# Ten of a layer's 17 position portions and a value product in four parts move into the first half steps of the next attention

### What does this kernel compute?

```python
x = x + L0_attn(layernorm(x))   # 16 heads of 8, relative positions (Transformer-XL shift)
x = x + L0_ffn(layernorm(x))    # one-head attention, then 8 experts of width 512, all computed and weighed by gates
x = x + L1_attn(layernorm(x))   # 16 heads of 64, rotary positions, causal
x = x + L1_ffn(layernorm(x))    # routed: expert 7 alone, weighed by its router probability

# L0_attn: position scores, then the shift that makes them relative
pos = einsum('bihd,jhd->bhij', q + v_bias, p)
attn = softmax((content + relative_shift(pos)) * scale)
# L1_ffn
probs = softmax(xf @ Wr.T)
h = gelu(xf @ W1[7] + b1[7], approximate=False)
y = (h @ W2[7] + b2[7]) * probs[:, 7:8]
```

### What was edited?

Of the 17 portions of "ln" four stay ahead of the norm's turn; three ("lx", one copied by ScalarE, two by VectorE) come right after the turn, where VectorE's two stand ahead of the low half of layer 1's input; ten ("r0" to "r9") go one each into the half steps of steps -6 to -2. `routed_down` is cut in four parts, one in each of the first four half steps. The bias and the result of the routed layer come one step later on VectorE. The products of the values use two banks and not four, since banks 6 and 7 are now used by portions for longer. The order of the row buffers changes for heads 10 to 13.

```diff
-SLOT = (0, 1, 2, 3) * 3 + (2, 3, 0, 1)
+SLOT = (0, 1, 2, 3) * 2 + (0, 1, 3, 2, 3, 2, 0, 1)
...
-VALUES = (3, 5, 6, 7)
+VALUES = (3, 5)
...
+DOWN = (0, 1, 2, 3)
+RAMP = 10
...
-    ("ln", "AAAAAAAAAAAAAAAAA", RING_M),
+    ("ln", "AAAA", RING_M),
+    ("lx", "ADD", RING_M),
+    ("r0", "A", RING_M),
...
+    ("r9", "A", RING_M),
...
-        def routed_down(pe, b):
-            pe.wait_ge(*after(b, "d_gelu_act", 3))
-            for i in range(NB):
-                for c in range(NF):
-                    last = pe.matmul(bank(1)[:, blk(i)], hm[c][:, blk(i)], k["d_w2"][:, c, :], start=c == 0, stop=c == NF - 1)
+        def routed_down(pe, b, i):
+            if i == 0:
+                pe.wait_ge(*after(b, "d_gelu_act", 3))
+            for c in range(NF):
+                last = pe.matmul(bank(1)[:, blk(i)], hm[c][:, blk(i)], k["d_w2"][:, c, :], start=c == 0, stop=c == NF - 1)
             last.then_inc(sem["d_down_pe"], 1)
...  ScalarE
                     fill("ln")
                     copy_xt(2)
+                    fill("lx")
...
                         if -5 < s_ <= -1:
                             c_v(2 * s_ + 8)
+                        if 2 * r < RAMP:
+                            fill("r%d" % (2 * r))
+                            fill("r%d" % (2 * r + 1))
...  VectorE
+                    fill("lx")
                     x_low(1)
...
-                        if b and s_ == -5:
+                        if b and s_ == -4:
                             routed_probability(dve, b - 1)
                             routed_bias(dve, b - 1)
-                        if b and s_ == -4:
+                        if b and s_ == -3:
                             routed_result(dve, b - 1)
...  TensorE
                 def c_v(w):
 
-                    if w in (2, 3):
-                        emptied(VALUES[w])
-                    if w >= 4:
-                        pe.wait_ge(*after(b, "c_v_dve" if w % 2 else "c_v_act", (w - 4) // 2))
+                    if w >= 2:
+                        pe.wait_ge(*after(b, "c_v_dve" if w % 2 else "c_v_act", (w - 2) // 2))
...
-                    if h < 0 and b:
+                    if h == 0 and b:
                         pe.wait_ge(*after(b - 1, "d_y_dve", 1))
...
                     fill("ln")
                     transposes(0, xn, "xt_pe", norm=4)
+                    fill("lx")
                     pe.wait_ge(*after(b, "xh_act", 1))
-                    if b:
-                        routed_down(pe, b - 1)
                     pe.wait_ge(*after(b, "xl_dve", 1))
                     for s_ in range(-6, CH + 4):
...
+                        if 2 * r < RAMP:
+                            fill("r%d" % (2 * r))
+                        if b and 2 * r in DOWN:
+                            routed_down(pe, b - 1, DOWN.index(2 * r))
                         if r < CH:
                             c_w(r, 1)
+                        if 2 * r < RAMP:
+                            fill("r%d" % (2 * r + 1))
+                        if b and 2 * r + 1 in DOWN:
+                            routed_down(pe, b - 1, DOWN.index(2 * r + 1))
                         if -5 < s_ < 0:
                             c_v(2 * s_ + 9)
```

More of the change, by code:

```diff
@@ L85 @@
     ("m7b", "D", RING_M),
-    ("ln", "AAAAAAAAAAAAAAAAA", RING_M),
+    ("ln", "AAAA", RING_M),
+    ("lx", "ADD", RING_M),
+    ("r0", "A", RING_M),
+    ("r1", "A", RING_M),
+    ("r2", "A", RING_M),
+    ("r3", "A", RING_M),
+    ("r4", "A", RING_M),
+    ("r5", "A", RING_M),
+    ("r6", "A", RING_M),
+    ("r7", "A", RING_M),
+    ("r8", "A", RING_M),
+    ("r9", "A", RING_M),
 )
@@ L189 @@
     "c_x_dve": 1, "d_stats": 4, "d_aggr": 4, "d_rstd": 2, "d_norm": 4, "d_xt_pe": 1, "d_xt_act": 1, "r_pe": 1, "r_dve": 4,
-    "r_exp_act": 1, "d_up_pe": 4, "d_gelu_act": 4, "d_down_pe": 1, "d_y_dve": 2, "d_x_dve": 3,
+    "r_exp_act": 1, "d_up_pe": 4, "d_gelu_act": 4, "d_down_pe": NB, "d_y_dve": 2, "d_x_dve": 3,
 }
@@ L656, in routed_gelu @@
             act.activation(hm[c], bank(HIDDEN[c]), ACT.Gelu, bias=k["d_b1"][:, c:c + 1]).then_inc(sem["d_gelu_act"], 1)
-        def routed_down(pe, b):
-            pe.wait_ge(*after(b, "d_gelu_act", 3))
-            for i in range(NB):
-                for c in range(NF):
-                    last = pe.matmul(bank(1)[:, blk(i)], hm[c][:, blk(i)], k["d_w2"][:, c, :], start=c == 0, stop=c == NF - 1)
+        def routed_down(pe, b, i):
[3 more added lines that the diff above has]
+                last = pe.matmul(bank(1)[:, blk(i)], hm[c][:, blk(i)], k["d_w2"][:, c, :], start=c == 0, stop=c == NF - 1)
             last.then_inc(sem["d_down_pe"], 1)
         def routed_bias(dve, b):
-            dve.wait_ge(*after(b, "d_down_pe", 0))
+            dve.wait_ge(*after(b, "d_down_pe", NB - 1))
             dve.tensor_tensor(ctxn[:], bank(1).rearrange("p (a d) -> p a d", a=NB), every_token("d_b2"), ALU.add
@@ L844, in c_v @@
                     act.wait_ge(*after(b, "c_v_pe", w))
-                    act.activation(v[:, w // 2, (w % 2) * S:(w % 2 + 1) * S], bank(VALUES[w % 4]), ACT.Copy
+                    act.activation(v[:, w // 2, (w % 2) * S:(w % 2 + 1) * S], bank(VALUES[w % 2]), ACT.Copy
                                    ).then_inc(sem["c_v_act"], 1)
@@ L1108, in c_v @@
                     dve.wait_ge(*after(b, "c_v_pe", w))
-                    dve.tensor_copy(v[:, w // 2, (w % 2) * S:(w % 2 + 1) * S], bank(VALUES[w % 4])).then_inc(sem["c_v_dve"], 1)
+                    dve.tensor_copy(v[:, w // 2, (w % 2) * S:(w % 2 + 1) * S], bank(VALUES[w % 2])).then_inc(sem["c_v_dve"], 1)
                 def c_turn(r, f):
@@ L1472, in c_v @@
                 def c_v(w):
-                    if w in (2, 3):
-                        emptied(VALUES[w])
-                    if w >= 4:
-                        pe.wait_ge(*after(b, "c_v_dve" if w % 2 else "c_v_act", (w - 4) // 2))
-                    three(bank(VALUES[w % 4]), (xh[:, blk(w // 2)], xl[:, blk(w // 2)]),
+                    if w >= 2:
+                        pe.wait_ge(*after(b, "c_v_dve" if w % 2 else "c_v_act", (w - 2) // 2))
+                    three(bank(VALUES[w % 2]), (xh[:, blk(w // 2)], xl[:, blk(w // 2)]),
                           half_pair("c_wv", slice((w % 2) * S, (w % 2 + 1) * S))).then_inc(sem["c_v_pe"], 1)
@@ L1540, in c_values @@
                 def c_values(c, j):
+                    if c == 0 and j == 0:
+                        emptied(6)
                     if j == 0:
@@ L1553, in c_project @@
                 def c_project(c):
+                    if c == 0:
+                        emptied(7)
                     pe.wait_ge(*after(b, "c_ct_act", c))
@@ L1725, in _ @@
                     routed_up(pe, B - 1, c)
-                routed_down(pe, B - 1)
+                for i in range(NB):
+                    routed_down(pe, B - 1, i)
 def split16(t):
```

### What did one profiled run look like?

One profiled execution on the slowest core, in us unless ns is written; L12 is line 12 of the kernel. 1 busy time (PEld: TensorE's weight loads), 2 busy tenths in 40 slices (PEclk: granted clock), 3 DMA queues, 4 the chain that ended last, 5 costly groups with the idle time before them and its releaser, 6 DMA issues.

```text
span 2738.6 us, 46677 instructions
## 1 busy us (share of the span) xinstructions
PE 2351.6 (86%) x16808; PEld 1412.6 (52%) x16808; DVE 1790.5 (65%) x4837; ACT 1769.1 (65%) x3549; POOL 722.0 (26%) x731
## 2 busy tenths in 40 slices
PE   2588988888988889889898898988988988988987
PEld 1244555455554556446555455555555555544654
DVE  3476576755867558766577666675586755865484
ACT  3376657755677557766477665775657765775664
POOL 2000263012620226102350035400262013610362
PEclk9589989988999999989898999998999989999999
DMA  4863302433043330433205321153403443042000
GB/s 162 331 204 149 148 35 99 152 154 154 5 143 128 159 134 33 158 139 135 101 32 190 150 111 81 67 184 135 174 5 113 138 173 139 1 170 78 1 5 5
DMA packets 101045, 319.98 MB, mean 117 GB/s; under 512 B 6984, under 2 KB 16848, under 8 KB 84176
## 3 DMA queue, kind: packets, MB, share of 16 engines
q1 hardware_dynamic: 100816, 317.01, 30.7%
HBM read 147.12 MB, written 169.87 MB: 116 GB/s over the span
## 4 chain that ended last, share of the span: by engine, by line
PE 60%; ACT 16%; DVE 12%; issue 7%; DMA 0%; POOL 0%; DVEq 0%; ACTq 0%
PE ps L1373 6%; PE ps L1458 6%; PE ps L1548 5%; PE ps L1460 5%; PE ps L1459 5%; PE ps L1498 5%; PE ps L1536 4%; PE ps L1386 4%; ACT v L787 3%; DVE ps L1019 3%; PE ps L511 2%; PE ps L506 2%; PE ps L461 2%; ACT pt L940 2%; PE ps L1359 2%
## 5 line engine op out<-in xcount | busy, mean ns | idle before, releaser
L787 ACT ACTIVATE v<-ps,mx 128x512 f32<-128x512 f32 x416 | 277.3, 691 | 92.4 <-DVE mx L1019 91.5
L1373 PE MATMUL ps<-k_ident,v 128*128 128x128 f32 x1664 | 253.1, 300 | 40.9 <-ACT v L787 16.1
L1373 PEld LDWEIGHTS ps<-k_ident,v 128*128 128x128 f32 x1664 | 201.1, 152 | 154.5 <-ACT v L787 56.5
L859 ACT ACTIVATE pt<-pt,mn 128x128 f32<-128x128 f32 (+3 forms) x512 | 279.7, 551 | 0.0
L744 POOL TENSOR_TENSOR pt<-pt 128x512 f16<-128x512 f32 x128 | 150.2, 1173 | 490.4 <-ACT pt L940 490.1
L1132 DVE CUSTOM_DVE_ANT_0 pt<-ps,k_mask_s 128x128 f32<-128x128 f32 (+3 forms) x512 | 236.9, 483 | 47.8 <-PE ps L1498 38.9
L1019 DVE CUSTOM_DVE_ANT_0 ps<-ps,work 128x512 f32<-128x512 f32 x352 | 235.0, 712 | 34.2 <-PE ps L1359 34.1
L723 POOL TENSOR_TENSOR work<-work 128x512 f32<-128x512 f32 x128 | 162.7, 1271 | 308.1 <-DVE work L1122 236.4
L1536 PE MATMUL ps<-k_ident,pt 128*128 128x128 f32 x1280 | 214.3, 283 | 31.4 <-ACT ext L873 31.4
L506 PE MATMUL ps<-pz,qv 32*128 32x128 f16 (+2 forms) x768 | 201.0, 297 | 35.2 <-DVE ext L529 10.2
L717 POOL TENSOR_SCALAR pt<-pt,inv 128x128 f32<-128x128 f32 (+1 forms) x256 | 198.0, 785 | 120.7 <-DVE inv L1141 120.0
(11 more groups left out here) (230 smaller groups left out, 5691.9 us busy)
## 6 DMA issues: line engine op xcount, KB each, us to landing
work<-spill SPq DMA_DIRECT2D x88, 1024.0 KB, 5.1
spill<-ext SPq DMA_DIRECT2D x64, 1280.0 KB, 4.5
spill<-v SPq DMA_DIRECT2D x32, 1280.0 KB, 4.5
spill<-work SPq DMA_DIRECT2D x32, 1280.0 KB, 4.6
ext<-spill SPq DMA_DIRECT2D x40, 1024.0 KB, 5.0
pt<-in_m_w SPq DMA_DIRECT2D x2, 2048.0 KB, 13.9
xin<-in_x SPq DMA_DIRECT2D x8, 256.0 KB, 2.7
out<-xo SPq DMA_DIRECT2D x8, 256.0 KB, 2.2
```

What stands on the lines that cost most here:

```text
L787: act.activation(score_rows(h)[:, i, :], bank((i + 2) % 4), ACT.Exp, bias=mx[:, h % 2, i, 0:1], scale=-1.0).then_inc(sem["a_exp_act"], 1)
L859: act.activation(p_, p_, ACT.Exp, bias=mn[:, h % 4, i:i + 1], scale=-1.0, accum_out=total[:, h % 4, i:i + 1]).then_inc(sem["c_exp_act"], 1)
L1373: last = pe.transpose(bank(4 + j % 2)[:, blk(i)], score_rows(h)[:, i, blk(j)], ident[:])
```

### How long did it take before?

| what | value |
|---|---|
| median of three runs | 2743.4 us |
| profiled execution, its own time | 2740.55 us |
| span of the profiled execution | 2738.6 us |
| TensorE busy | 2351.6 us (86%) |
| VectorE busy | 1790.5 us (65%) |
| ScalarE busy | 1769.1 us (65%) |
| GpSimd busy | 722.0 us (26%) |
| mean granted clock of TensorE | 0.916 of full |
| chain that ended last, by engine | TensorE 60%, ScalarE 16%, VectorE 12%, issue 7% |

### What did the forecast say?

It took 17 portions, paced by ScalarE's copies, and the value product in series to hold up layer 1's first product. Savings of 39 + 5 + 3 = 47 us gave 2697 us, between 2675 and 2727.

### Did it help?

The edit saved 1.6% of the run time.

The changed kernel takes 2699.11 us (middle of four runs, 2696.76 to 2700.16) against 2744.14 us before (2740.35 to 2745.05): a ratio of 0.9837, 95% interval 0.982 to 0.9854, or 45 us faster. The profiled execution has a span of 2697.8 us against 2738.6 us, which is 40.8 us; the one of the kernel before was the shortest of its four.

What follows compares the result with a forecast made beforehand.

Steps and rivals of the forecast that it cites:

- Removed, forecast 11.6 us a sequence: Ahead of layer 1's first product: portions and value product leave the series, saving 7.5 plus 4.1 us a sequence.
- forecast 7.5: Hidden layer's end to ScalarE's norm copy: 13 of 17 portions removed, 8.5 us, of which 7.5 kept.
- forecast 4.1: Norm copy to layer 1's first product: 7.2 us before, about 3.1 us after, saving 4.1 us.
- The value product's share of it: From norm copy to layer 1's first product: value product (6.52 us) leaves the series; the stretch saves 4.1 us.
- Added in the ramp, forecast 5.1 us: Layer 1's half steps: overruns of 1.6 and 1.2 us plus 2.3 us for low clock, per sequence.
- 1.6 for the work: First four half steps, holding portions and product parts: each overruns by 0.4 us, 1.6 us in all.
- 2.3 for the low clock: Ramp's beginning: no long busy stretch comes ahead, so it starts at low clock, costing 2.3 us more.
- forecast 1.2 as the portions' cost: The six half steps after the first four: each overruns by 0.2 us, 1.2 us in all.
- Six full sequences at 6.5 us each: Six sequences have the whole gain, 11.6 us removed less 5.1 added, 6.5 us each: 39 us.
- The first sequence, forecast 5 us: First sequence, which has no value product: about 5 us gained.
- The last sequence, forecast 3 us: Last sequence, which has no portions: about 3 us gained.
- The way to a slower kernel: Clock low through the ramp: products take twice as long, over 12 us a sequence, about 2755 us; slower given 0.07.

### Why was the prediction right, and where its terms were off?

**The outcome: 2699.1 us measured, 2697 us forecast.** The main cause is that 13 of 17 portions left the series ahead of the norm's turn, where ScalarE copied one after the other at about 0.65 us each while VectorE had nothing to do. With these portions moved and the value product left in one piece ahead of layer 1's first product, the kernel took 2697.1 us (ratio 0.9831, 0.9815 to 0.9846), the whole of the gain. With the product moved and the portions left where they were it took 2732.8 us; with neither moved and only the enablers of the change (bank and buffer order, later bias and result) 2751.1 us.

The forecast took 11.6 us off each of six full sequences ahead of the first rotary turn and put 5.1 us back in the ramp, the half steps up to the twelfth turn; the first sequence was to give 5 us and the last 3. Times below are of the fourth sequence where no other is named, and turns are counted from the end of layer 0's last sum.

**Removed, forecast 11.6 us a sequence: right.** The first rotary turn moved from 23.2 to 11.2 us, so 12.0 us (10.5 us in the fifth to seventh sequences, in which it had stood at 21.8 us). ScalarE's copy of the turned norm came 8.7 us earlier (forecast 7.5), and the stretch from it to the first turn became 3.3 us shorter (forecast 4.1).

**The value product's share of it was no gain.** The sum counted 4.1 us a sequence for taking the product out of the series, and 1.6 us plus a part of the low clock for what it costs in the half steps. The two cancel. With the product back in series it took 5.40 us and hid the three portions and VectorE's low half that otherwise stand alone; the fifth turn came at 20.6 us against 21.0 us in the full change. A half step leaves TensorE about 0.7 us while VectorE turns, and this holds a portion (the half steps stayed at 1.6 us with the portions alone) or most of a product part (turns 1 to 5: 7.6 us with the product alone, 6.4 with neither). It does not hold both: turns 1 to 5 took 9.8 us, and still 8.2 us at full clock.

**Added in the ramp, forecast 5.1 us: the size nearly right, its parts not.** Turns 1 to 12 took 26.9 us instead of 22.4, so 4.5 us. In the first four half steps 2.4 us were added where 3.9 us were forecast (1.6 for the work, 2.3 for the low clock). The forecast left out that the change takes the routed bias out of these steps, which alone gives 1.0 us (7.4 to 6.4 us with only the enablers). Against those 6.4 us 3.4 were added. Filling TensorE's gaps with idle products kept the clock at 1.00 and shortened the steps from 9.8 to 8.2 us, so 1.6 us of it was the low clock and 1.8 us the work. From the fifth turn on 2.1 us were added, forecast 1.2 as the portions' cost. The portions cost 0.5 us there; 1.6 us are the routed result, which the change puts one step later, into a step in which VectorE reduces scores (eighth turn to ninth 4.4 us, before 2.65). The forecast has no term for this edit. Undone in a kernel that had only the enablers, it gave 2744.7 us instead of 2751.1. Undone in the full change, it gave 2685.7 us instead of 2699.1 (about 11 us by the ratios to the kernel before), though of the 16.2 us between the two profiled spans only about 5 lie in layer 1's parts of the six full sequences.

**Six full sequences at 6.5 us each: the sum right, in part by luck.** By the end of layer 1's last sum of the first sequence the profile is 0.5 us ahead, by that of the seventh 39.3 us: 38.8 / 6 = 6.5 us. By the twelfth turn the gain was 7.4 to 7.5 us in three of these sequences and 6.0 in the other three, and layer 1's parts as a whole gained 46.7 us. Layer 0's parts gave 7.8 us of it back: they took 179.6 to 180.0 us, before the change 179.8 in the second sequence and down to 177.4 in the sixth and seventh. The forecast had no term for this loss, and its cause is not shown.

**The first sequence, forecast 5 us, gave 0.5.** The step that failed is its price for the ramp. TensorE was busy for only 5.28 of the 10 us from 330 us on, and the granted clock is 0.50 from 340 to 350 us and 0.57 from 350 to 360 us, before the change 0.50 and 0.56. The ramp began 5.6 us earlier but within this same low stretch, so that more of its products ran at 1.2 GHz: its turns 1 to 12 took 28 us instead of 23.7. With the gaps filled they took 21.8 us at a clock of 1.00, and the time from layer 0's end to layer 1's last sum was 6.3 us shorter. The Trainium skill, page "TensorE: Matmul & The Clock Gate", part 1, has as its rule that "the default state is throttled, and activity releases the throttle"; the trace agrees in this, with 1.00 in place of 0.50 once the waits held products. The 0.5 us is of one execution of each kernel. The first sequence runs the same code in three kernels with the portions moved, and ends at 473.2, 473.3 and 474.6 us; in four with the portions in place it ends at 475.0 to 477.1 us. The means are 2.1 us apart, still under half of the forecast.

**The last sequence, forecast 3 us, gave 1.5:** 40.8 us of the two spans' difference less the 39.3 us up to the seventh. With no portions beside it the product cost nothing in the half steps (turns 1 to 5 took 6.5 us), but the later result cost the same as in the other sequences (eighth turn to ninth 4.4 us).

**The total.** The parts read from the two profiles add up to 40.8 us, the forecast's to 47. The medians of four runs differ by 45.0 us, since the profiled execution of the kernel before was its shortest (2740.35 us). That the forecast time is within 2 us of the median is so in part luck.

**The way to a slower kernel did not come.** The forecast named as the strongest one that the clock stays low through the whole ramp of some 22 us. In the full sequences it was 0.66 from 660 to 670 us and 1.00 from 670 to 680 us, where the kernel before still showed 0.69. With the portions moved alone it was 0.83 and then 1.00.

### What carries over to other kernels?

Fillers belong where each engine has a gap, one to a gap: a group of them that one engine copies in a row, past the end of the wait that it was meant to cover, is a series of its own, and here moving 13 of 17 was worth all of the 1.6%. Whether sharing the 17 copies between ScalarE and the idle VectorE, without moving them, would have given as much was not tried. Before a second kind of work is put into the same gaps, add up what a gap holds; here the second kind only paid for itself. And look at the small edits that make room for a move: a result of 2.1 us put one step later landed on the engine that sets the pace there, and without the moves it made most of a loss of 7 us over the kernel.

### What did the runs show of the hardware that had not been expected?

Products that nothing reads can keep up the granted clock, from 0.50 to 1.00 in the first sequence's ramp, but they must fit in the waits. In the full sequences two products of 128x512 f16 ahead of each portion, and a few more around the turn, delayed the norm's copy by 1.5 us, and so gave back all of the 1.6 us that the clock had won.

The same piece of code can meet different low stretches of the clock. Layer 0's part of a sequence took 179.6 us in five sequences in a row of the changed kernel. When only the routed bias and result stood one step earlier, it took 177.0 to 177.4 us in three of these, without the low clock (0.57 and 0.72) that two places in it had shown, and 180.0 us in another. In that one kernel the mean clock of the part was 0.94 at 177.0 us and 0.91 at 180.0 us. So a small edit can come with a gain or loss of two or three us a sequence that is not its own; what decides where the low stretches fall was not found.
